# Layer 1 of a graph-and-expert network: weighting and adding an expert's output on two engines

## The chip, the cores and the metric

One Trainium2 chip, all eight of its cores. Each core works on 8 of the 64 graphs and never talks to another core. The metric is the device time in microseconds of the slowest core, the median of several executions. A profile is one execution, recorded on every core; its rows below are those of the slowest core.

## The reference, cut to what matters

The input is 64 graphs of 128 tokens with 128 features each, and an adjacency matrix for each graph. Two layers follow one another, each a graph step and then a mixture of experts, each on a layer norm of its input and added to it:

```python
x = x + L0_gnn(layernorm(x), adj)        # all 128 tokens
x = x + L0_ffn(layernorm(x))             # 8 experts, the best two of each token, hidden width 256
x = x + L1_gnn(layernorm(x), adj)
x = x + L1_ffn(layernorm(x))             # 8 experts, hidden width 128
```

The graph step of layer 1 changes only the first 25 tokens of a graph (its node groups hold no others). The other 103 tokens are the untouched ones: they go from the first mixture of experts straight to the second. That second mixture computes, on the normalised tokens,

```python
out = tokens
for e in range(8):
    h = gelu(tokens @ w1[e] + b1[e])
    y = h @ w2[e] + b2[e]
    out = out + combine[:, e:e + 1] * y   # combine: the two routing weights of a token, else 0
```

so that each expert's output of a token is multiplied by one number of that token and added up over the experts.

## The kernel before, in words

Tokens lie on partitions. The work of the two mixtures is cut into 48 steps, one expert of one group of tokens each (`STEPS`, L34 to L36). Steps 0 to 23 are layer 0 (kind 0), three groups of 2, 2 and 4 graphs by eight experts. Steps 24 to 39 are layer 1 on the untouched tokens (kind 1): two groups of four graphs, 103 tokens of each graph on 103 partitions, so that one step has a tile of 103 x 512 (four graphs by 128 features). Steps 40 to 47 are layer 1 on the 25 touched tokens of all graphs (kind 2), packed four graphs to 100 partitions, a tile of 100 x 256.

A step runs through three engines. TensorE computes z, the first product, in three passes (`z_mm`, L735). ScalarE applies the gelu into a ring of eight hidden tiles (`gelu`, L364). TensorE computes y, the second product, into one of two PSUM banks (`y_mm`, L754; L766 waits until the step two before has been read out of the same bank, by the semaphore `acc_done`). VectorE then reads y from PSUM, multiplies each graph's 128 columns by the token's weight for this expert and adds them to the result: `acc` (L500), one instruction per graph (L515), in two halves that each count `acc_done` up by one. In kind 1 the result is `out_r`, and a step has four such instructions. The first is preceded by `residual` (L463) on GpSimd (POOL in the rows), which sets `out_r` to the tokens plus their normalised form, and by `b2add` (L521), which adds the mixed second biases.

The rest of the program, layer norms, routing (`pick`, L593, here called the score step: it takes the best two experts and their softmax weights, the `share` of a token), the graph steps and splits of weights, is put beside the steps by hand-written lists, one for each engine: `PE_PLACES`, `ACT_PLACES`, `DVE_PLACES` (L68 to L104). An entry names a piece of work, its group, and the step and part behind which it stands in that engine's program. Every engine works strictly in the order of its program. VectorE reads step i's y in turn i + 3 of its loop (L722 to L727). So `score2`, the routing of the touched tokens, at (40, 2), stands behind the `acc` of step 37, and the `acc` of steps 38 and 39 stands behind `score2`.

`POOL_PLACES` (L114) is a list too, but all its entries stand before the loop (step -1): POOL runs small pieces one behind the other, each when its input is ready. They are the power functions of layer norms (`stats…`, L453, output `rstd`) and routing (`score…`, L472, output `power`, which the score step waits for at L630), and the residuals (`res…`, L466). POOL has no part in the steps.

SyncE issues all large transfers. At the end of its program (L349 to L357) it waits for `acc_done` of the last step of each kind 1 group and stores that group's `out_r` (103 rows of 2 KB, L352), then waits for step 47 and stores `out_c` (100 rows, L355), and at last waits until all three stores have landed.

Of the kernel before, what the change touches and what calls it, by code (L numbers as in the profile page):

```python
# [8 lines left out]
ALU = mybir.AluOpType  # L9
# [3 lines left out]
P = 128  # L13
# [3 lines left out]
E = 8  # L17
# [10 lines left out]
REST = P - CORE  # L28
# [15 lines left out]
Z_RING = 3  # L44
HID_RING = 8
Y_RING = 2
T = 512

PIECE = 512
# [57 lines left out]
def spread(places):  # L107
# [12 lines left out]
]  # L120
PE_BESIDE, ACT_BESIDE, DVE_BESIDE = spread(PE_PLACES), spread(ACT_PLACES), spread(DVE_PLACES)
POOL_BESIDE = spread(POOL_PLACES)
# [4 lines left out]
def run_beside(steps, beside, i, part):  # L127
    for step, n in beside.get((i, part), ()):
        steps[step](n)
# [13 lines left out]
def ms(m):  # L143
    return slice(m * PACK, (m + 1) * PACK)
# [10 lines left out]
def program(nc, a, outs):  # L155
    ctx = ExitStack()
    with ctx:
        def sb(name, shape, dt=F32):
            return ctx.enter_context(nc.sbuf_tensor(name, shape, dt))
# [48 lines left out]
        x2 = sb("x2", [P, B, P])  # L208
        x2c = sb("x2c", [P, PACKS, P])
        x3c = sb("x3c", [P, PACKS, P])  # L210
        out_r = sb("out_r", [P, B, P])
        out_c = sb("out_c", [P, PACKS, P])

# [56 lines left out]
        def hid0_bank(n, c):  # L270
# [3 lines left out]
            warm_set pool_consts supp_t_zero gate_w_hi gate_w_lo eps_done w_hi_done w_lo_done  # L274
            fuse_step fuse_d fuse_pow fuse_done
            adj_done x_b2_done agg0_ps agg0_done hid0_ps hid0_done x1_ps x1_done
            score_b_done z_ready gelu_done y_done acc_done
            block_eye deg_step deg_pow dinv_done block_row_done norm_ps norm_t_done tok_ps norm_tok_done
            agg1_ps agg1_done hid1_ps hid1_b_done hid1_done supp_t_ps supp_t_done supp_ps supp_done
            conv_ps conv_b_done conv_done fuse_ps x3c_done""".split()  # L280
# [11 lines left out]
        def wide(ap, dim, n):  # L292
            return ap.unsqueeze(dim).to_broadcast([*ap.shape[:dim], n, *ap.shape[dim:]])

        def flat(ap):
            return ap.rearrange("p b d -> p (b d)")
# [13 lines left out]
        @block_ctx.sync  # L310
        def _(sp):
            def load_group(n):
                at = slice(FROM[n] // 2, (FROM[n] + SIZES[n]) // 2)
                count = SIZES[n] // 2
                sp.dma_start(x_in[:, gs(n), :].rearrange("p (q b) d -> p q (b d)", q=count),
                             a["x"][at].rearrange("q p d -> p q d")).then_inc(x_loaded[n], 16)
                sp.dma_start(adj[:, gs(n), :].rearrange("p (q b) d -> p q (b d)", q=count),
                             a["adj"][at].rearrange("q p d -> p q d")).then_inc(adj_loaded[n], 16)

            def load_piece(i):  # L320
                sp.dma_start(stage[:, i, :], a["e_w"][i]).then_inc(w_loaded[i], 16)

            load_group(0)
            sp.dma_start(gnn0[:, :], a["gnn0"]).then_inc(s["gnn0_loaded"], 16)
            load_group(1)
            load_piece(0)
            load_piece(W1_PIECES)
            load_piece(1)
            load_group(2)
            load_piece(W1_PIECES + 1)  # L330
            load_piece(2)
            load_piece(W1_PIECES + 2)
            load_piece(3)
            load_piece(W1_PIECES + 3)
            sp.dma_start(b2_diag[:, :, :], a["b2_diag"]).then_inc(s["b2_loaded"], 16)
            sp.dma_start(block[:, :, :], a["block"]).then_inc(s["block_loaded"], 16)
            sp.dma_start(middle[:, :], a["middle"]).then_inc(s["middle_loaded"], 16)
            load_piece(4)
            load_piece(5)
            sp.dma_start(late_in[:, :], a["late"]).then_inc(s["late_loaded"], 16)  # L340
            load_piece(W1_PIECES + 4)
            load_piece(W1_PIECES + 5)
            for n in range(GROUPS):
                sp.wait_ge(s["acc_done"], 2 * L0_END[n])
                sp.wait_ge(ex[0]["b2_done"], n + 1)
                for b in range(FROM[n], FROM[n] + SIZES[n]):
                    at = b % PACK * CORE
                    sp.dma_start(x2c[at:at + CORE, b // PACK, :], x2[REST:P, b, :]).then_inc(x2c_loaded[b // PACK], 16)
            for m in range(PACKS):  # L349
                sp.wait_ge(s["acc_done"], 2 * L1_END[m])  # L350
                sp.wait_ge(ex[1]["b2_done"], m + 1)
                sp.dma_start(outs[0][:, ms(m), :], out_r[0:REST, ms(m), :]).then_inc(stored[m], 16)  # L352
            sp.wait_ge(s["acc_done"], 2 * len(STEPS))
            sp.wait_ge(ex[2]["b2_done"], 1)
            sp.dma_start(outs[1], out_c[0:PACKED, :, :]).then_inc(stored[PACKS], 16)  # L355
            for n in range(PACKS + 1):
                sp.wait_ge(stored[n], 16)  # L357
# [89 lines left out]
        @block_ctx.gpsimd  # L447
        def _(pool):
            def rstd_pow(k, n):
                at = ln_groups[k][n]  # L450
                r = ln_rows[k]
                pool.wait_ge(ln[k]["var"], n + 1)
                nc.gpsimd.tensor_tensor(rstd[k][0:r, at], var_eps[k][0:r, at], pow_half[0:r, 0:at.stop - at.start], ALU.pow)\  # L453
                    .then_inc(ln[k]["rstd"], 1)

            def x_b2_add(n):
                pool.wait_ge(ln[0]["normed"], n + 1)
                if n == 0:
                    pool.wait_ge(s["gnn0_loaded"], 16)
                nc.gpsimd.tensor_tensor(x_in[:, gs(n), :], x_in[:, gs(n), :], wide(g0_b2[:, :], 1, SIZES[n]), ALU.add)\  # L460
                    .then_inc(s["x_b2_done"], 1)

            def residual(k, n, dst, src, norm):  # L463
                at, r = groups[k][n], ROWS[k]
                pool.wait_ge(ln[norm]["normed"], n + 1)
                nc.gpsimd.tensor_tensor(dst[0:r, at, :], src[0:r, at, :], normed[norm][0:r, at, :], ALU.add)\  # L466
                    .then_inc(ex[k]["res"], 1)

            def soft_pow(k, n):
                at, r = groups[k][n], ROWS[k]  # L470
                pool.wait_ge(ex[k]["soft_d"], n + 1)
                nc.gpsimd.tensor_tensor(power[k][0:r, at], pow_base[0:r, 0:at.stop - at.start], exponent[k][0:r, at], ALU.pow)\  # L472
                    .then_inc(ex[k]["soft_e"], 1)

            nc.gpsimd.memset(pow_half[:, :], -0.5).then_inc(s["pool_consts"], 1)
            nc.gpsimd.memset(pow_base[:, :], 2.718281828459045).then_inc(s["pool_consts"], 1)
            nc.gpsimd.memset(supp_t[:, :, :], 0.0).then_inc(s["supp_t_zero"], 1)
            pool.wait_ge(s["pool_consts"], 2)
            def degree_pow(_):
                pool.wait_ge(s["deg_step"], 3)  # L480
                nc.gpsimd.tensor_tensor(raised[:, :], safe_degree[:, :], pow_half[:, 0:PAIRS], ALU.pow)\
                    .then_inc(s["deg_pow"], 1)

            def fuse_exp(_):
                pool.wait_ge(s["fuse_d"], 1)
                nc.gpsimd.tensor_tensor(fw[2][:, :], pow_base[:, 0:5], fw[1][:, :], ALU.pow).then_inc(s["fuse_pow"], 1)

            steps = {"stats0": lambda n: rstd_pow(0, n), "stats1": lambda n: rstd_pow(1, n),
                     "stats2": lambda n: rstd_pow(2, n), "stats3": lambda n: rstd_pow(3, n),
                     "stats4": lambda n: rstd_pow(4, n), "norm0": x_b2_add, "degree": degree_pow, "fuse_w": fuse_exp,  # L490
                     "score1": lambda n: soft_pow(1, n), "score2": lambda n: soft_pow(2, n),
                     "res1": lambda n: residual(1, n, out_r, x2, 3), "res2": lambda n: residual(2, n, out_c, x3c, 4)}
            run_beside(steps, POOL_BESIDE, -1, 0)

        @block_ctx.vector
        def _(dve):
            V = nc.vector
            accumulated = [0]

            def acc(i, part):  # L500
                kind, n, e = STEPS[i]
                r, g = ROWS[kind], BLOCKS[kind][n]
                if i:
                    dve.wait_ge(s["acc_done"], 2 * i - 1 + part)
                if part == 0:
                    dve.wait_ge(s["y_done"], i + 1)
                    if e == 0 and kind:
                        dve.wait_ge(ex[kind]["res"], n + 1)
                    if e == 0:
                        dve.wait_ge(ex[kind]["rows"], n + 1)  # L510
# [9 lines left out]

            def b2add(k, n):  # L521
                at, r = groups[k][n], ROWS[k]
                begun = (0, L0_END[-1], L1_END[-1])[k] + n * E
                assert accumulated[0] != 2 * begun + 1
                if accumulated[0] > 2 * begun:
# [513 lines left out]
```

## Time and profile before

| what | us |
|---|---|
| time, median of 3 runs (135.72 to 139.01) | 135.81 |
| time of the profiled execution | 136.45 |
| its span on the slowest core, first to last instruction | 134.7 |
| spans of the eight cores | 132.7 to 134.7 |
| TensorE busy, VectorE busy, POOL busy in that span | 124.0, 92.2, 21.1 |

The time of an execution is the span of its slowest core and 1.75 us around it (136.45 less 134.7). Times in the rows count from the start of the span. A busy time says that an engine had work, not that the work set the end.

### The profile page before, as it was taken

The page shows a single profiled execution, that of the slowest core. Times are in us where ns is not written, and L with a number is a line of the kernel's source. Part 1 is how long each engine was busy: PE and PEld are TensorE (multiplying, and loading weights), DVE is VectorE, ACT ScalarE, POOL GpSimd, SP SyncE. Part 2 cuts the span into 40 slices and gives each one's busy share as a digit, 9 for nine tenths or more (in the row PEclk, how much of TensorE's full clock was granted, in tenths as well). Part 3 has the DMA queues.
Part 4 walks back from the last instruction along what each step waited for, and adds up shares of the span by engine and source line. Part 5 has one row for each costly group of instructions (what it writes and reads, how often), then busy time and mean ns, then how long its engine had stood idle before and what let it go on. Part 6 is the DMA issues. An engine that isn't in the chain of part 4 may idle for free.

```text
span 134.7 us, 2583 instructions; the slowest of 8 cores (132.7 to 134.7 us)
## 1 busy us (share of the span) xinstructions
PE 124.0 (92%) x891; PEld 109.4 (81%) x891; DVE 92.2 (68%) x384; ACT 52.9 (39%) x106; POOL 21.1 (16%) x29
## 2 busy tenths in 40 slices
PE   6995998999999999999999999999999999988820
PEld 4673796869999998898969999698997999886810
DVE  0626589968967753766566386799998379988830
ACT  4042436563646654645425423216040433332400
POOL 2235023060300000015111030025110002220000
PEclk9999599999999999999999999999999999999996
DMA  4899999300000000000000000000000000000010
GB/s 109 172 298 297 305 353 312 110 0 0 5 0 2 8 5 0 0 6 4 5 0 0 0 0 0 7 13 0 2 0 5 0 12 26 25 5 2 22 47 24
DMA packets 4186, 7.34 MB, mean 55 GB/s; under 512 B 436, under 2 KB 2016, under 8 KB 4046
## 3 DMA queue, kind: packets, MB, share of 16 engines
q1 hardware_dynamic: 4030, 7.09, 17.4%
q10 hardware_dynamic: 144, 0.10, 0.4%
q8 instruction: 7, 0.11, 0.3%
q14 instruction: 5, 0.04, 0.1%
HBM read 6.56 MB, written 0.52 MB: 53 GB/s over the span
## 4 chain that ended last, share of the span: by engine, by line
PE 81%; DVE 6%; DMA 5%; issue 2%; ACT 1%; SPq 1%; POOL 1%; DVEq 0%
PE y L772 34%; PE z L750 8%; PE z L752 8%; PE z L751 8%; DMA x_in<-in_x 5%; PE pb L795 2%; PE y L919 2%; PE pa L844 2%; PE pc L885 2%; DVE out_c L515 1%; PE pb L802 1%; PE pb L844 1%; PE pc L802 1%; PE pc L876 1%; PE pb L876 1%
## 5 line engine op out<-in xcount | busy, mean ns | idle before, releaser
L772 PE MATMUL y<-stage,hid 128*128 128x128 f32 (+2 forms) x416 | 59.1, 277 | 0.5 <-DVE out_c L515 0.5
L772 PEld LDWEIGHTS y<-stage,hid 128*128 128x128 f32 (+2 forms) x416 | 52.6, 182 | 6.6 <-issue 4.1
L371 ACT ACTIVATE hid<-z,tiny 128x256 f32<-128x256 f32 (+3 forms) x72 | 38.3, 543 | 36.2 <-PE z L752 36.1
L515 DVE SCALAR_TENSOR_TENSOR x<-y,chosen,x 128x128 f32<-128x128 f32 x64 | 19.3, 345 | 15.4 <-PE y L772 14.8
L750 PE MATMUL z<-xt_hi,w_hi 128*128 128x256 f32 (+3 forms) x72 | 29.1, 404 | 0.0
L752 PE MATMUL z<-xt_hi,w_lo 128*128 128x256 f32 (+3 forms) x72 | 23.0, 320 | 0.0
L751 PE MATMUL z<-xt_lo,w_hi 128*128 128x256 f32 (+3 forms) x72 | 23.0, 320 | 0.0
L515 DVE SCALAR_TENSOR_TENSOR out_r<-y,share,out_r 103x128 f32<-103x128 f32 x64 | 18.0, 343 | 3.4 <-PE y L772 2.5
L453 POOL TENSOR_TENSOR rstd<-var_eps,pow_half 128x2 f32<-128x2 f32 (+4 forms) x11 | 9.0, 815 | 71.4 <-DVE var_eps L556 71.4
L752 PEld LDWEIGHTS z<-xt_hi,w_lo 128*128 128x128 f32 x72 | 13.6, 188 | 0.7
L750 PEld LDWEIGHTS z<-xt_hi,w_hi 128*128 128x128 f32 x72 | 13.8, 191 | 0.5 <-issue 0.3
L751 PEld LDWEIGHTS z<-xt_lo,w_hi 128*128 128x128 f32 x72 | 13.8, 192 | 0.1
L919 PE MATMUL y<-warm 128*128 128x256 bf16 x55 | 9.9, 346 | 1.1 <-DVE warm L720 1.1
L919 PEld LDWEIGHTS y<-warm 128*128 128x128 bf16 x55 | 6.6, 123 | 3.3 <-DVE warm L720 1.1
L515 DVE SCALAR_TENSOR_TENSOR out_c<-y,share,out_c 100x128 f32<-100x128 f32 x16 | 4.7, 345 | 1.1 <-PE y L772 0.7
L562 DVE TENSOR_SCALAR normed<-x,mean_var,rstd 128x128 f32<-128x128 f32 (+1 forms) x16 | 4.5, 340 | 0.8 <-POOL rstd L453 0.8
L551 DVE BATCH_NORM_STATS2 stats<-x_in 128x6 f32<-128x128 f32 x8 | 1.8, 282 | 4.7 <-DMA x_in<-in_x 4.7
L472 POOL TENSOR_TENSOR power<-pow_base,exponent 103x4 f32<-103x4 f32 (+1 forms) x3 | 2.7, 909 | 14.9 <-DVE exponent L612 14.9
L688 DVE TENSOR_TENSOR w_lo<-stage,w_hi 128x512 fp32r<-128x512 f32 x6 | 4.1, 686 | 0.9 <-ACT w_hi L362 0.9
L362 ACT ACTIVATE xt_hi<-pa 128x412 fp32r<-128x412 f32 (+1 forms) x3 | 1.4, 470 | 7.7 <-PE pa L815 7.7
L362 ACT ACTIVATE w_hi<-stage 128x512 fp32r<-128x512 f32 x6 | 3.7, 621 | 0.9 <-DMA stage<-in_e_w 0.9
L795 PE MATMUL pb<-agg_t,gnn 128*128 128x256 f32 (+1 forms) x8 | 3.9, 572 | 0.1
(166 smaller groups left out, 133.4 us busy)
## 6 DMA issues: line engine op xcount, KB each, us to landing
stage<-in_e_w SPq DMA_DIRECT2D x12, 256.0 KB, 9.1
late_in<-in_late SPq DMA_DIRECT2D x1, 1408.0 KB, 12.9
out_rest<-out_r SPq DMA_DIRECT2D x2, 206.0 KB
gnn<-in_gnn SPq DMA_DIRECT2D x1, 320.0 KB, 5.5
x_in<-in_x SPq DMA_DIRECT2D x2, 128.0 KB, 4.5
adj<-in_adj SPq DMA_DIRECT2D x2, 128.0 KB, 4.4
x_in<-in_x SPq DMA_DIRECT2D x1, 256.0 KB, 8.8
adj<-in_adj SPq DMA_DIRECT2D x1, 256.0 KB, 9.0
```

The lines of the kernel that those rows point to most:

```text
L362: return nc.scalar.activation(dst, src, ACT.Copy)
L371: nc.scalar.activation(hid[:, q % HID_RING, 0:w], z[q % Z_RING][:, 0:w], ACT.Gelu, bias=bias)\
L453: nc.gpsimd.tensor_tensor(rstd[k][0:r, at], var_eps[k][0:r, at], pow_half[0:r, 0:at.stop - at.start], ALU.pow)\
L515: last = V.scalar_tensor_tensor(out=dst[0:r, b, :], in0=y[i % Y_RING][0:r, j * P:(j + 1) * P], scalar=weights_of[kind][0:r, b, e:e + 1], i ...
L562: last = V.tensor_scalar(normed[k][0:r, b, :], src[0:r, b, :], mean_var[k][0:r, b, 0:1], rstd[k][0:r, b:b + 1], ALU.subtract, ALU.mult)
L688: V.tensor_tensor(w_lo[:, at], stage[:, i, :], w_hi[:, at].bitcast(F32), ALU.subtract)\
L750: mm(dst, w_hi[:, cols], xt_hi[kind][:, span], start=True, stop=False)
L751: mm(dst, w_hi[:, cols], xt_lo[kind][:, span], start=False, stop=False)
L752: mm(dst, w_lo[:, cols], xt_hi[kind][:, span], start=False, stop=True).then_inc(s["z_ready"], 1)
L772: last = mm(y[i % Y_RING][0:r, j * P:(j + 1) * P], hid[:, q % HID_RING, j * r:(j + 1) * r], stage[:, piece, at:at + P], start=(c == 0), st ...
L795: mm(hid0_bank(n, c)[:, 0:g], g0_w1[:, c * P:(c + 1) * P], agg0_t[:, 0:g], start=True, stop=True)\
L919: mm(y[1][:, 0:2 * P], warm[:, 0:P], warm[:, :], start=True, stop=True)
```

## The change

A step of kind 1 is split. VectorE makes one product of the whole tile, y times the weights, into an SBUF tile `weighted` (a ring of two), and counts `acc_done` up by two at once; nothing is left for the second half. POOL adds `weighted` to `out_r` and counts a new semaphore, `added`. POOL runs these 16 additions in a loop over the steps, so seven of its small pieces get a place in that loop. VectorE waits for `added` before it writes a tile of the ring again, and SyncE's stores of `out_r` wait for `added`. Kinds 0 and 2 stay as they are.

```diff
+WEIGHTED_RING = 2
 POOL_PLACES:
-    ("stats3", 1, -1, 0), ("res1", 1, -1, 0), ("stats2", 1, -1, 0), ("score1", 1, -1, 0), ("stats4", 0, -1, 0),
-    ("res2", 0, -1, 0), ("score2", 0, -1, 0),
+    ("stats3", 1, 24, 0), ("res1", 1, 26, 0), ("stats2", 1, 26, 0), ("score1", 1, 29, 0), ("stats4", 0, 34, 0),
+    ("res2", 0, 35, 0), ("score2", 0, 38, 0),
...
+        weighted = sb("weighted", [P, WEIGHTED_RING, T])
...
 sync:
             for m in range(PACKS):
-                sp.wait_ge(s["acc_done"], 2 * L1_END[m])
+                sp.wait_ge(s["added"], (m + 1) * E)
                 sp.wait_ge(ex[1]["b2_done"], m + 1)
...
 gpsimd:
             run_beside(steps, POOL_BESIDE, -1, 0)
+            for i in range(L0_END[-1], L1_END[-1]):
+                _, m, e = STEPS[i]
+                k = i - L0_END[-1]
+                run_beside(steps, POOL_BESIDE, i, 0)
+                if e == 0:
+                    pool.wait_ge(ex[1]["b2_done"], m + 1)
+                if k:
+                    pool.wait_ge(s["added"], k)
+                pool.wait_ge(s["acc_done"], 2 * i + 2)
+                nc.gpsimd.tensor_tensor(flat(out_r[0:REST, ms(m), :]), flat(out_r[0:REST, ms(m), :]),
+                                        weighted[0:REST, k % WEIGHTED_RING, :], ALU.add).then_inc(s["added"], 1)
...
 vector:
+            def weigh(i):
+                _, m, e = STEPS[i]
+                k = i - L0_END[-1]
+                dve.wait_ge(s["y_done"], i + 1)
+                dve.wait_ge(ex[1]["rows"], m + 1)
+                if k >= WEIGHTED_RING:
+                    dve.wait_ge(s["added"], k - WEIGHTED_RING + 1)
+                V.tensor_tensor(weighted[0:REST, k % WEIGHTED_RING, :].rearrange("p (b d) -> p b d", b=PACK),
+                                y[i % Y_RING][0:REST, :].rearrange("p (b d) -> p b d", b=PACK),
+                                wide(share[1][0:REST, ms(m), e], 2, P), ALU.mult).then_inc(s["acc_done"], 2)
...
 in acc:
-                if i:
+                if i and kind != 1:
                     dve.wait_ge(s["acc_done"], 2 * i - 1 + part)
+                if kind == 1:
+                    if part == 0:
+                        weigh(i)
+                    return
```

## Rows read from the trace of the kernel before

**Rows 1.** The page: busy time of each engine, and the chain that ended last.
```profile
PE 124.0 (92%) x891; PEld 109.4 (81%) x891; DVE 92.2 (68%) x384; ACT 52.9 (39%) x106; POOL 21.1 (16%) x29
...
PE 81%; DVE 6%; DMA 5%; issue 2%; ACT 1%; SPq 1%; POOL 1%; DVEq 0%
```

**Rows 2.** Waits: engine line <- what it waited for, us in total, times, longest.
```profile
PE y L772 <- DVE out_c L515: 0.5, 1, 0.5
...
SPq L357 <- DMA out_core<-out_c: 4.3, 1, 4.3
```

**Rows 3.** Timeline of SyncE: start us, us, what; the second and third store.
```profile
123.38 0.26 SPq L352 DMA_DIRECT2D out_rest<-out_r  x1
129.58 0.29 SPq L355 DMA_DIRECT2D out_core<-out_c  x1
```

**Rows 4.** Stretches of time: busy time of each engine, clock, DMA share of 16, GB/s.
```profile
130.00:131.00 1.00, 0.00 (x0) 0.00 (x0) 0.00 (x0) 0.00 (x0) 0.00 (x0) 1.00 0.28 87
132.50:133.50 1.00, 0.00 (x0) 0.00 (x0) 0.00 (x0) 0.00 (x0) 0.00 (x0) 0.50 0.06 25
133.50:134.00 0.50, 0.00 (x0) 0.00 (x0) 0.00 (x0) 0.00 (x0) 0.00 (x0) 0.50 0.05 16
```

**Rows 5.** Groups of instructions by shape: count, busy us, mean ns of one, idle before.
```profile
L515 DVE SCALAR_TENSOR_TENSOR out_r<-y,share,out_r 103x128 f32<-103x128 f32 x64 | 18.0, 343 | 3.4 <-PE y L772 2.5 <-DVE out_r L515 0.7
L668 DVE TENSOR_TENSOR norm_t<-pa,dinv 128x512 f32<-128x512 f32 x1 | 0.7, 692 | 0.0
L466 POOL TENSOR_TENSOR out_r<-x,normed 103x512 f32<-103x512 f32 x2 | 2.5, 1270 | 5.3 <-DVE normed L562 5.3
```

**Rows 6.** Timeline of VectorE, 113 to 123.5 us: start us, us, instructions.
```profile
113.45 1.13 DVE L515 SCALAR_TENSOR_TENSOR out_r<-y,share,out_r 103x128 f32<-103x128 f32 x4
114.50 0.59 DVE L562 TENSOR_SCALAR normed<-x3c,mean_var,rstd 100x128 f32<-100x128 f32 x2
115.01 2.15 DVE L515 SCALAR_TENSOR_TENSOR out_r<-y,share,out_r 103x128 f32<-103x128 f32 x8
117.08 0.35 DVE L590 TENSOR_TENSOR xt_lo<-pb,xt_hi 128x200 fp32r<-128x200 f32 x1
117.58 1.13 DVE L515 SCALAR_TENSOR_TENSOR out_r<-y,share,out_r 103x128 f32<-103x128 f32 x4
118.62 0.18 DVE L606 TENSOR_REDUCE score<-pb 100x16 f32<-100x32 f32 x1
...
120.53 0.18 DVE L633 TENSOR_TENSOR second<-chosen,power 100x16 f32<-100x16 f32 x1
...
121.20 2.15 DVE L515 SCALAR_TENSOR_TENSOR out_r<-y,share,out_r 103x128 f32<-103x128 f32 x8
```

**Rows 7.** Timeline of POOL, the same stretch.
```profile
113.63 0.69 POOL L453 TENSOR_TENSOR rstd<-var_eps,pow_half 100x2 f32<-100x2 f32 x1 [15.62 <-DVE var_eps L556]
115.17 0.73 POOL L466 TENSOR_TENSOR out_c<-x3c,normed 100x256 f32<-100x256 f32 x1 [0.85 <-DVE normed L562]
119.35 0.70 POOL L472 TENSOR_TENSOR power<-pow_base,exponent 100x2 f32<-100x2 f32 x1 [3.45 <-DVE exponent L612]
```

**Rows 8.** Timeline of TensorE: y of steps 36 and 37.
```profile
114.79 1.04 PE L772 MATMUL y<-stage,hid 128*103 128x128 f32 x8
116.44 1.04 PE L772 MATMUL y<-stage,hid 128*103 128x128 f32 x8
```

**Rows 9.** Timelines of POOL and VectorE: a hand-over from one to the other.
```profile
61.13 1.17 POOL L486 TENSOR_TENSOR fw<-pow_base,fw 128x5 f32<-128x5 f32 x1
...
62.33 0.16 DVE L701 TENSOR_REDUCE fw_col<-fw 128x1 f32<-128x5 f32 x1 [0.62 <-POOL fw L486]
```

**Rows 10.** Timelines of POOL and VectorE early on: two additions of one shape.
```profile
7.31 0.73 POOL L460 TENSOR_TENSOR x_in<-x_in,gnn 128x256 f32<-128x256 f32 x1 [1.74 <-DMA gnn<-in_gnn]
10.96 0.90 POOL L460 TENSOR_TENSOR x_in<-x_in,gnn 128x256 f32<-128x256 f32 x1 [0.72 <-DVE normed L562]
...
10.79 0.48 DVE L572 SCALAR_TENSOR_TENSOR adj<-tiny,eps_col,adj 128x256 f32<-128x256 f32 x1
```

More of the change, by code:

```diff
@@ L276, in program @@
             adj_done x_b2_done agg0_ps agg0_done hid0_ps hid0_done x1_ps x1_done
-            score_b_done z_ready gelu_done y_done acc_done
+            score_b_done z_ready gelu_done y_done acc_done weighted added
             block_eye deg_step deg_pow dinv_done block_row_done norm_ps norm_t_done tok_ps norm_tok_done
@@ L522, in b2add @@
                 at, r = groups[k][n], ROWS[k]
+                assert k != 1 or accumulated[0] <= 2 * (L0_END[-1] + n * E)
                 begun = (0, L0_END[-1], L1_END[-1])[k] + n * E
```

## The prediction, as it was put on record

> **What bounds the kernel now.** I read the page first. TensorE is busy 92% of the span and holds 81% of the chain that ended last; VectorE, which the change relieves, has 68% and 6%, and POOL, which gets the new work, was busy 21.1 us of 134.7 [rows 1]. Next the waits between engines: over the whole span TensorE's second products waited for VectorE once, 0.5 us, and that in the touched tokens, which the change leaves alone [rows 2]. So up to about 117 us TensorE sets the pace, and a shorter instruction on VectorE there shortens nothing. What the change is worth must be read in the tail.
>
> The tail has two branches. One is the computation of the touched tokens: their routing on VectorE (the score step, 118.6 to 121.3), which TensorE waits for, then eight short steps, and the store of `out_c`, issued at 129.58 [rows 3]. The chain and SyncE's wait (4.3 us for `out_core`, [rows 2]) name this branch as the end. The view by stretches of time contradicts them. The reader is to look at the last column: from 132.5 to 133.5, with all compute engines idle, something still moves 25 GB/s at a DMA share of 0.06, one engine of sixteen; it runs out before 134.0 (16 GB/s in that last half microsecond) [rows 4], and the span ends at 134.7. At 25 GB/s, 206 KB (103 rows of 2 KB) take 8.2 us. That is the store of the second `out_r`, issued at 123.38: a slow transfer that starts late. The `out_c` store is the faster one, 87 GB/s for both together at 130 to 131, with a share of 0.28 [rows 4]; its 100 KB are through by then but for what stands behind the other on its engine. The span ends 11.3 us after its issue, so the end hangs on when `out_r` is complete, at VectorE's last addition of step 39 (121.20 + 2.15 = 123.35 [rows 6]), and not on the touched tokens.
>
> The Trainium skill bears on this in "DMA: Bandwidth & Descriptors", section "Why a DMA increments its semaphore by 16 and not by 1": a copy is spread over the largest number of engines, up to 16, that divides the slowest dimension on both sides. 103 is a prime, so one engine by that rule; the trace's 0.06 of 16 agrees.
>
> **The change part by part, and the sum.** *VectorE.* 64 instructions of 343 ns go, four to a step; a step's four take 1.13 and eight take 2.15 [rows 5, 6]. In their place come 16 products of 103 x 512 from PSUM with a weight spread along the features. The same operation in the same form, PSUM times a spread column, is in the trace once: 692 ns [rows 5]. The upper bound is the 1.13 of the four instructions it replaces; I take 0.69, since operation, source and size agree. The steps' VectorE work falls from 18.0 to 11.1 us. Ahead of the tail this is hidden under TensorE, as it was.
>
> *POOL.* It gets 16 additions of 103 x 512 in SBUF. It does that operation now, in `residual`: 1270 ns [rows 5]. One slower case gives the upper bound: of two additions of 128 x 256 one took 0.73 and one 0.90, the latter while VectorE read two SBUF operands [rows 10]; 1.27 x 0.90/0.73 = 1.57. VectorE's product reads PSUM and SBUF, so I take 1.27. "GPSIMD Engine Reference" of the Trainium skill, section "Elementwise — side-by-side cycle accounting", speaks against the move: it has POOL about twice as slow in a two-input addition. Here it is 1.27 against 0.69, which agrees.
>
> *New waits.* POOL's small pieces now stand behind additions, and VectorE's product of step i waits for the addition of step i-2. Hand-overs: VectorE to POOL 0.08 (115.17 against 114.50 + 0.59); POOL to VectorE 0.03 (61.13 + 1.17 = 62.30, then 62.33), taken as 0.04; POOL on its own semaphore between these, 0.06 as an estimate [rows 6, 7, 9]. On VectorE an instruction that waits for nothing starts 0.08 ahead of its predecessor's end (114.50 against 114.58). Now the tail, in time of the old span:
>
> - The product of step 34 takes 113.45 to 114.14. POOL's rstd ends at 114.32 as before [rows 7], the norm follows at 114.36 (0.14 earlier), the product of 35 runs 114.87 to 115.56.
> - POOL: addition 34 from 114.32 to 115.59; the residual of the touched tokens, 0.73 [rows 7], to 116.32; addition 35 to 117.59; addition 36 from 117.65 to 118.92.
> - y of step 36 ends at 115.83, of 37 at 117.48 [rows 8]. The product of 36 runs 115.93 to 116.62 and `xt_lo` comes 0.5 earlier than 117.08, so the scores are ready. The product of 37 waits for the ring: addition 35 + 0.04 = 117.63, to 118.32. The score step starts at 118.24, not 118.62: **0.38 gained.**
> - The routing's power function stands at (38, 0), behind addition 37. That runs 118.98 to 120.25, so the power runs to 120.95, where it ended at 120.05 [rows 7]. VectorE's `second`, which needs it, goes from 120.53 to 120.99: **the gain is gone and 0.46 lost.**
> - The product of step 38 starts at 121.66 (121.20 + 0.46) and ends at 122.35, that of 39 at 122.96. Additions: 38 from 122.43 to 123.70, 39 from 123.76 to 125.03. The store is issued at about 125.06, where it was 123.38: **1.68 later.**
>
> The shares account for it: 0.46 from the late power, and 3.29 us from the end of the share (121.74) to the last addition (125.03), against 2.07 (121.28 to 123.35): 1.22, as two additions on POOL stand behind the last products.
>
> *What else moves.* The touched tokens come 0.46 later: `out_c` issues at about 130.0. It stays hidden, since the other store then has more than 4 us to run. The seven moved pieces of POOL cost nothing else I can find. TensorE's y of step i waits for the product of step i-2, which is earlier; only the products of 28 and 37 are held by the ring, by 0.3 and 0.1, and TensorE comes back to that bank only behind another y and z. The first group's store also moves, with 15 us to spare. If TensorE's cover were gone, a late product would cost its lateness in each step.
>
> Sum: span 134.7 + 1.68 = 136.4; with the 1.75 around it 138.1 for the profiled execution (136.45 before). That execution lies 0.64 above the median; all cores run the same tail, so I carry the 1.7 to the median: **137.5 us**, 1.2% slower. The own range of this case is 137.0 to 138.2, from hand-overs and overlaps of 0.04 to 0.1 over some eight links.
>
> **The rivals.**
>
> *POOL's additions are stretched.* At 1.57 each, and the residual at 0.90, the chain above reads: addition 35 ends at 118.36, 37 at 121.62, the power at 122.32, the share at 123.11, addition 39 at 127.00: 3.65 later, 139.5. It decides from about 1.43 an addition on (2% is 2.7 us, 1.0 above the forecast, over six additions). For it: the 0.90, and that the score step is made of short operations on two SBUF operands while additions 36 and 37 run. Against: the two residuals of this very shape took 1270 on average and ran in VectorE's busy stretches, and score operations move few elements. The Trainium skill names the mechanism ("GPSIMD Engine Reference", section "Key points": the two engines share SBUF interfaces, with contention where VectorE has two SBUF inputs); rows 10 agree, and no row shows it for the operations of the tail.
>
> *Not slower: the computation sets the end.* If the chain is right and the end hangs on the touched tokens, the additions and the store are hidden; and if then POOL serves the power in time, all that remains is the score step 0.38 earlier: 135.4. It decides if `out_r`'s store lands before `out_c`'s. For it: chain and wait, which name `out_core`. Against: the 25 GB/s up to 133.5, one engine alone, when `out_c` had been seen to move on several [rows 4].
>
> *The power is not late.* If POOL's queue has drained before the score step, the share comes 0.38 earlier and only the 1.22 counts: 0.84, 136.7. It takes additions under about 1.1 us; no row has that.
>
> *The change does less than it says*, that is the product takes 1.13: the chain above, worked again with 1.13, has the share at 122.08 and addition 39 ending at 125.81: 2.46 later, 138.3. The 692 ns row speaks against it.
>
> **How the numbers follow.** Forecast 0.69, stretched additions 0.13, not slower 0.08, power in time 0.06, dear product 0.04. The range, 136.3 to 139.0, holds the forecast, the late or early power, the dear product and the lower part of the stretched additions; left out are the not-slower case and stretches above 1.5, some 0.17. A measurement of this kernel tells about 2% from no change, 133.1 to 138.5. Faster by more: 0.02 (a part of the not-slower case that I can't work out). Slower by more: 0.17 (stretched, dear product, the forecast's upper edge for the rest). Within: 0.81.
>
> **What would show it.** In the changed profile: products of about 690 ns and additions of about 1270 on lines of their own; `second` waiting some 0.9 us for POOL's `power`; the second `out_rest` issued 1.7 us later behind POOL's last addition, with a 25 GB/s tail to the end; TensorE's busy time as before. Wrong would be: additions above 1.4; a store that ends ahead of `out_core`; TensorE waiting for the products before 117 us; or an unchanged span.

## The result, and the profile after

The changed kernel takes 142.77 us (142.58 to 154.78, median of 4) beside 135.78 of the kernel before on the same chip: ratio 1.054, 95% interval 1.0473 to 1.0608. It is slower, by 7.0 us, where 1.7 were forecast; 142.8 lies above the range. The rows below are of an execution of 142.67 us; its slowest core has a span of 140.9, its fastest 136.8. Ratios, here and below, leave out executions disturbed on one die and medians do not, so a median can lie off its ratio.

The page, to be read against [rows 1]: busy time of each engine, the TensorE clock in 40 slices (tenths of full speed), the chain that ended last.

```profile
PE 126.8 (90%) x891; PEld 113.2 (80%) x891; DVE 92.0 (65%) x336; ACT 52.7 (37%) x106; POOL 41.4 (29%) x45
...
PEclk9999999999999999999999999999975799996896
...
PE 68%; DVE 14%; DMA 4%; POOL 3%; issue 3%; ACT 2%; SPq 1%; DVEq 0%; ACTq 0%
```

The row of the clock in the page of the kernel before, on its slowest core:

```profile
PEclk9999599999999999999999999999999999999996
```

VectorE's busy time has not fallen (92.0, was 92.2), though the products take 10.8 us in place of 18.0: something gave 7 us back. VectorE's part of the chain went from 6% to 14%.

The waits of TensorE, to [rows 2]: for the share (step 42), for the norm (step 29) and for the relu of the graph step, `hid` (step 33). For the share it waited 0.5 us before (last line); the other two are new:

```profile
PE pb L864 <- DVE share L667: 1.5, 1, 1.5
PE pa L844 <- DVE normed L591: 1.4, 1, 1.4
...
PE pc L914 <- DVE hid L705: 0.5, 1, 0.5
```

```profile
PE pb L835 <- DVE share L638: 0.5, 1, 0.5
```

The groups of instructions, to [rows 5]; the first two are the two halves of the change:

```profile
L505 POOL TENSOR_TENSOR out_r<-out_r,weighted 103x512 f32<-103x512 f32 x16 | 20.3, 1271 | 15.2 <-DVE weighted L520 14.7
...
L520 DVE TENSOR_TENSOR weighted<-y,share 103x512 f32<-103x512 f32 x16 | 10.8, 687 | 8.2 <-issue 5.1 <-PE y L801 2.0 <-POOL out_r L505 0.7
...
L591 DVE TENSOR_SCALAR normed<-x,mean_var,rstd 103x128 f32<-103x128 f32 x8 | 3.7, 527 | 0.0
...
L705 DVE TENSOR_SCALAR hid<-hid 128x424 f32<-128x424 f32 x2 | 2.2, 1114 | 0.1
...
L646 DVE TENSOR_TENSOR ranked<-reaches,tiny 100x16 f32<-100x16 f32 x1 | 1.1, 1140 | 0.0
```

1271 and 687 ns are as forecast. The other rows are instructions that the change does not touch. Before, they read:

```profile
L562 DVE TENSOR_SCALAR normed<-x,mean_var,rstd 103x128 f32<-103x128 f32 x8 | 2.2, 339 | 0.0
...
L676 DVE TENSOR_SCALAR hid<-hid 128x424 f32<-128x424 f32 x2 | 0.8, 383 | 0.1
...
L617 DVE TENSOR_TENSOR ranked<-reaches,tiny 100x16 f32<-100x16 f32 x1 | 0.2, 177 | 0.0
```

What they have in common is seen in the two timelines side by side (start, duration). VectorE, the routing of the touched tokens, to [rows 6]:

```profile
121.88 0.69 DVE L520 TENSOR_TENSOR weighted<-y,share 103x512 f32<-103x512 f32 x1 [0.71 <-POOL out_r L505]
...
122.71 0.24 DVE L639 MAX8 sorted_scores<-score 100x8 f32<-100x8 f32 x2
...
123.35 1.14 DVE L646 TENSOR_TENSOR ranked<-reaches,tiny 100x16 f32<-100x16 f32 x1
124.52 0.18 DVE L647 SCALAR_TENSOR_TENSOR order<-exceeds,ranked 100x16 f32<-100x16 f32 x1
...
125.37 0.17 DVE L662 TENSOR_TENSOR second<-chosen,power 100x16 f32<-100x16 f32 x1
...
125.94 0.17 DVE L667 TENSOR_TENSOR share<-picked,per_total 100x16 f32<-100x16 f32 x1
```

POOL in the same stretch, to [rows 7]:

```profile
120.48 3.98 POOL L505 TENSOR_TENSOR out_r<-out_r,weighted 103x512 f32<-103x512 f32 x3
124.41 0.71 POOL L474 TENSOR_TENSOR power<-pow_base,exponent 100x2 f32<-100x2 f32 x1
126.95 2.61 POOL L505 TENSOR_TENSOR out_r<-out_r,weighted 103x512 f32<-103x512 f32 x2 [1.84 <-DVE weighted L520]
```

`ranked`, 16 elements on each partition, starts at 123.35 and ends at 124.49, when POOL's third addition ends (120.48 + 3.98 = 124.46). The product from PSUM and MAX8, which run beside the additions too, have their usual length. `second` waits for nothing: the power ended at 125.12. From the end of the share (126.11) to that of POOL's last addition (129.56) it is 3.45 us.

The stretches of time (busy time of PE, PEld, DVE, ACT, POOL, then the granted clock). Core 5, the slowest:

```profile
104.20:107.60 3.40, 3.40 (x18) 3.40 (x16) 0.02 (x1) 0.00 (x0) 0.00 (x0) 0.50 0.00 0
107.60:111.00 3.40, 3.40 (x15) 3.33 (x16) 0.69 (x1) 1.62 (x3) 0.82 (x1) 0.50 0.00 0
...
128.10:131.50 3.40, 3.40 (x19) 3.40 (x18) 1.83 (x6) 0.94 (x3) 1.39 (x2) 0.50 0.02 5
```

Core 7, the fastest, in the first of these:

```profile
104.20:107.60 3.40, 3.40 (x31) 3.38 (x31) 0.69 (x1) 1.78 (x4) 0.60 (x1) 1.00 0.00 0
```

Behind the wait for the relu, and again behind the one for the share, TensorE on core 5 works at 0.50, the lower of its two levels (1.2 GHz), for 6.8 and then 3.4 us: 18 matmuls in 3.4 us where core 7 gets 31 through. At the matmuls that wait for the relu core 5 is 0.86 us behind core 7 (103.68 and 102.82), at the one that waits for the share 4.11 (126.17 and 122.06): the 6.8 us at half the clock cost 3.25. Which core this strikes differs: core 7 has the same three waits (1.5, 1.4 and 0.5 us) and keeps its clock. Cores 0 and 1 stand at 0.81 from about 97 to 124 us and end at 140.0 and 140.3; no run here tells why. A fall behind a wait was there to be seen before the change: on the slowest core of the kernel before, TensorE waited 1.1 us for `adj` until 11.4 and then worked at 0.50 from 13 to 16 us (the 5 in its row of the clock).

The second store of `out_r`, to [rows 3], on core 5 and on core 7:

```profile
129.59 0.26 SPq L354 DMA_DIRECT2D out_rest<-out_r  x1
```

```profile
125.48 0.26 SPq L354 DMA_DIRECT2D out_rest<-out_r  x1
```

Both spans end 11.3 us behind it (140.9 and 136.8), as in [rows 3, 4].

### The profile page after: what moved, and what is told of

Same layout as the page of the kernel before. It is cut to its first block, busy times and chain, and to the rows that moved or that the text cites. A ratio compares the mean times of both kernels' runs of the same rounds, so it can differ in the third digit from the quotient of the medians.

```text
span 140.9 us, 2580 instructions; the slowest of 8 cores (136.8 to 140.9 us)
## 1 busy us (share of the span) xinstructions
PE 126.8 (90%) x891; PEld 113.2 (80%) x891; DVE 92.0 (65%) x336; ACT 52.7 (37%) x106; POOL 41.4 (29%) x45
## 4 chain that ended last, share of the span: by engine, by line
PE 68%; DVE 14%; DMA 4%; POOL 3%; issue 3%; ACT 2%; SPq 1%; DVEq 0%; ACTq 0%
PE y L801 28%; PE z L779 7%; PE z L781 7%; PE z L780 7%; DMA x_in<-in_x 4%; PE pc L914 3%; DVE normed L591 2%; DVE weighted L520 2%; POOL out_r L505 2%; PE pb L824 2%; PE y L948 1%; DVE out_c L543 1%; PE pb L831 1%; PE pa L873 1%; PE pb L873 1%
## 5 line engine op out<-in xcount | busy, mean ns | idle before, releaser
L801 PE MATMUL y<-stage,hid 128*128 128x128 f32 (+2 forms) x416 | 60.8, 282 | 0.5 <-DVE out_c L543 0.5
L801 PEld LDWEIGHTS y<-stage,hid 128*128 128x128 f32 (+2 forms) x416 | 54.8, 188 | 5.6 <-issue 3.1
L779 PE MATMUL z<-xt_hi,w_hi 128*128 128x256 f32 (+3 forms) x72 | 29.7, 412 | 0.0
L505 POOL TENSOR_TENSOR out_r<-out_r,weighted 103x512 f32<-103x512 f32 x16 | 20.3, 1271 | 15.2 <-DVE weighted L520 14.7
L781 PE MATMUL z<-xt_hi,w_lo 128*128 128x256 f32 (+3 forms) x72 | 23.6, 328 | 0.0
L520 DVE TENSOR_TENSOR weighted<-y,share 103x512 f32<-103x512 f32 x16 | 10.8, 687 | 8.2 <-issue 5.1
L948 PE MATMUL y<-warm 128*128 128x256 bf16 x55 | 9.0, 325 | 1.1 <-DVE warm L749 1.1
L591 DVE TENSOR_SCALAR normed<-x,mean_var,rstd 128x128 f32<-128x128 f32 (+1 forms) x16 | 6.0, 435 | 0.8 <-POOL rstd L455 0.8
L914 PE MATMUL pc<-hid,late_in 128*128 128x48 f32 (+3 forms) x20 | 4.5, 414 | 0.5 <-DVE hid L705 0.5
L914 PEld LDWEIGHTS pc<-hid,late_in 128*128 128x128 f32 x20 | 4.4, 308 | 0.7 <-DVE hid L705 0.7
(167 smaller groups left out, 142.8 us busy)
```

The lines of the kernel that those rows point to most:

```text
L505: nc.gpsimd.tensor_tensor(flat(out_r[0:REST, ms(m), :]), flat(out_r[0:REST, ms(m), :]), weighted[0:REST, k % WEIGHTED_RING, :], ALU.add).t ...
L520: V.tensor_tensor(weighted[0:REST, k % WEIGHTED_RING, :].rearrange("p (b d) -> p b d", b=PACK), y[i % Y_RING][0:REST, :].rearrange("p (b d ...
L591: last = V.tensor_scalar(normed[k][0:r, b, :], src[0:r, b, :], mean_var[k][0:r, b, 0:1], rstd[k][0:r, b:b + 1], ALU.subtract, ALU.mult)
L779: mm(dst, w_hi[:, cols], xt_hi[kind][:, span], start=True, stop=False)
L781: mm(dst, w_lo[:, cols], xt_hi[kind][:, span], start=False, stop=True).then_inc(s["z_ready"], 1)
L801: last = mm(y[i % Y_RING][0:r, j * P:(j + 1) * P], hid[:, q % HID_RING, j * r:(j + 1) * r], stage[:, piece, at:at + P], start=(c == 0), st ...
```

## The experiments

The theory after this reading: (A) while a POOL addition runs, VectorE's norms, relus and operations on two SBUF tiles are held until it ends; (B) TensorE waits for them, and on some cores its clock falls to half behind the wait; (C) the last addition, and with it the slow store, comes later. The rival is the forecast's own sum: only the late power and the last additions count.

**Additions without traffic.** All waits and the order stay; POOL computes a power of 103 x 5 (1.17 to 1.25 us) in each addition's place. It leaves out the 16 additions.

```diff
-nc.gpsimd.tensor_tensor(flat(out_r[0:REST, ms(m), :]), flat(out_r[0:REST, ms(m), :]),
-                        weighted[0:REST, k % WEIGHTED_RING, :], ALU.add)
+nc.gpsimd.tensor_tensor(quiet[0:REST, :], pow_base[0:REST, :], pow_base[0:REST, :], ALU.pow)
```

> Leaves out the 16 additions of the untouched tokens: POOL runs a power of 103 x 5 in place of each, about 1.17 us long (such a row took 1165 ns before), with almost no SBUF traffic; order, waits and ring stay as in the changed kernel. Theory (POOL's long additions hold back VectorE's instructions that read or write SBUF on both of its ways, such as the norm and the relu; TensorE then waits and its clock falls): the norm is back from 527 to 340 ns, TensorE no longer waits 1.4 us ahead of the transposes of step 29, the granted clock stays full on all cores until the end, and what is left is the late store: 137.3, between 136.8 and 137.8. Rival (the order of POOL's queue and the ring hold the chain): the same waits stay, 141 or more.

138.5 us, ratio 1.0199 (1.0108 to 1.0291), the median 0.7 above the expected range. The norms, one line on core 5 (min/median/max ns), are short again; and now `second` waits for the power, as the forecast had it (0.65 us in the routing of the touched tokens), and TensorE's wait for the share is 0.9 us, where it was 0.5 before and 1.5 in the changed kernel (both on core 6):

```profile
L592 DVE TENSOR_SCALAR normed<-x,mean_var,rstd x4: 335/340/341, 88.5 to 89.2; 103x128 f32<-103x128 f32 x4
```

```profile
119.09 0.17 DVE L663 TENSOR_TENSOR second<-chosen,power 100x16 f32<-100x16 f32 x1 [0.65 <-POOL power L475]
```

```profile
PE pb L865 <- DVE share L668: 0.9, 1, 0.9
```

In the execution profiled (137.01 us) all eight cores end at 134.2 to 134.7, some 1.5 behind the 132.7 to 133.3 of six cores of the kernel before (profiled elsewhere): that is the forecast's mechanism, near its 1.7. In each of the other three executions a single core ends at 136.3 to 136.9, the rest at 135.2 or before; the median is theirs, and no trace shows what held those cores. So the forecast's mechanism is worth 2% at most, and the additions' traffic, not POOL's being busy, the rest.

**Additions without the change.** The kernel before, and POOL adds 16 times into a spare tile that nobody reads; POOL's small pieces stand where the changed kernel has them.

```diff
+pool.wait_ge(s["acc_done"], 2 * i + 2)
+nc.gpsimd.tensor_tensor(spare[0:REST, 0, :], spare[0:REST, 0, :], spare[0:REST, 1, :], ALU.add)
```

> The kernel before, plus 16 additions of 103 x 512 on POOL into a spare tile that nobody reads, at the places and behind the waits that the changed kernel's additions have. VectorE keeps its four instructions a step, and the store does not wait for POOL. Theory (additions hold VectorE back): norms and relus of the untouched stage take 2 to 3 times as long, TensorE waits over 1 us at the transposes of step 29 and at the rows of step 42, the clock falls on several cores: 141, between 139 and 142.5, since only the store's two additions are missing. Rival (it is the new waits, product behind addition and store behind addition): 136, under 137.

141.05 us, ratio 1.0361 (1.0263 to 1.046). VectorE's old accumulations from PSUM keep their 341 ns, but this time `exceeds`, one instruction ahead of `ranked`, stands where an addition begins (POOL, then VectorE, core 4):

```profile
122.11 1.32 POOL L503 TENSOR_TENSOR spare<-spare 103x512 f32<-103x512 f32 x1 [0.17 <-POOL spare L503]
```

```profile
122.21 1.25 DVE L627 TENSOR_TENSOR exceeds<-score,sorted_scores 100x16 f32<-100x16 f32 x1
123.50 0.18 DVE L628 TENSOR_TENSOR ranked<-reaches,tiny 100x16 f32<-100x16 f32 x1
```

Additions that nobody waits for in the computation cost 3.6% by themselves, and `second` did not wait for the late power either: (A) holds. What is held depends on where an addition falls: the norms of `x` took 419 ns on average and the relus 416, less than expected, and at step 29 TensorE waited 0.5 us instead of over 1; it waited 1.0 for the share of the second untouched group and 1.5 at step 42.

**Halved additions.** Each addition in two of 103 x 256.

```diff
+for half in (slice(0, T // 2), slice(T // 2, T)):
+    nc.gpsimd.tensor_tensor(flat(out_r[0:REST, ms(m), :])[:, half], flat(out_r[0:REST, ms(m), :])[:, half],
+                            weighted[0:REST, k % WEIGHTED_RING, half], ALU.add).then_inc(s["added"], 1)
```

> The changed kernel, each addition of POOL cut into two of 103x256. Theory (a VectorE instruction between SBUF tiles is held until the POOL instruction that runs has ended, not for as long as POOL has work): no norm of the untouched tokens above 1.0 us (0.34 and the 0.65 of half an addition; the longest was 1.44), ranked at 0.4 to 0.85 (was 1.14); 141.5, from 140 to 143. Rival (held as long as POOL has additions to do, or slowed in proportion): the longest norm 1.3 or more, ranked 1.1 or more, 142.8 or above.

139.7 us, ratio 1.0312 (1.0294 to 1.033), 0.3 below the expected range. The longest norm is 883 ns, not 1435 (min/median/max, core 5), and in the routing two instructions are held for half as long each:

```profile
L592 DVE TENSOR_SCALAR normed<-x,mean_var,rstd x4: 337/820/883, 88.6 to 90.9; 103x128 f32<-103x128 f32 x4
```

```profile
120.06 0.61 DVE L647 TENSOR_TENSOR ranked<-reaches,tiny 100x16 f32<-100x16 f32 x1
120.70 0.65 DVE L648 SCALAR_TENSOR_TENSOR order<-exceeds,ranked 100x16 f32<-100x16 f32 x1
```

The hold lasts to the end of the POOL instruction that runs, not to the end of POOL's work. But shorter additions hold more instructions: the four norms took 2.63 us together, where whole additions had 2.61, and TensorE's waits for the share and the norm did not shrink. The relu's mean did, from 1114 ns:

```profile
PE pb L865 <- DVE share L668: 1.7, 1, 1.7
PE pa L845 <- DVE normed L592: 1.4, 1, 1.4
```

```profile
L706 DVE TENSOR_SCALAR hid<-hid 128x424 f32<-128x424 f32 x2 | 1.0, 479 | 0.1
```

TensorE no longer waits for the relu, and with that wait the early fall of the clock has gone: no core is below the full clock between 85 and 121 us.

**POOL only writes.** A memset of 103 x 1024 (956 ns) in place of each addition, which are left out.

```diff
+nc.gpsimd.memset(spare[0:REST, :, :], 0.0)
```

> The changed kernel with a POOL memset of 103x1024 into a spare tile in place of each addition, with the same order and waits: POOL writes SBUF and reads nothing. Leaves out the 16 additions. If what is shared is the way in for reads and the way out for writes, each for itself: instructions with one SBUF source that run two elements at a time (the norms) are held, mean above 0.45, and those with two SBUF sources (exponent, ranked) are not, 0.17 and 0.18; 139.5, from 138 to 141. Rival (only reads meet): norms 0.34, 138.5 or below. Rival (any of POOL's instructions holds both kinds): ranked above 0.5, 140 to 142.

135.92 us, ratio 1.0028 (1.0003 to 1.0052), 2 us below the expected range. The durations are the first theory's, the time is not:

```profile
L591 DVE TENSOR_SCALAR normed<-x,mean_var,rstd 103x128 f32<-103x128 f32 x8 | 2.8, 525 | 0.0
...
L646 DVE TENSOR_TENSOR ranked<-reaches,tiny 100x16 f32<-100x16 f32 x1 | 0.2, 175 | 0.0
```

Norms are held by POOL's writes; `ranked`, with two SBUF sources, ran beside a memset (117.23 to 118.18) and is not. The held norms cost TensorE a wait of 0.5 us here and the relus (672 ns) none, no core lost its clock between 85 and 128 us, and with 0.95 us a piece on POOL the power is only 0.4 late (`second` starts 0.67 behind `first`, 0.27 in the changed kernel).

**The clock.** Matmuls into unused PSUM banks ahead of TensorE's waits: at the norm (step 29) and the share (step 42), then also at the relu (step 33).

```diff
+("fill", 0, 29, 0), ("xt1", 1, 29, 0),
+("fill", 2, 33, 1), ("supp_t", 0, 33, 1),
+("fill", 1, 42, 0), ("rows2", 0, 42, 0),
...
+for _ in range((12, 13, 7)[k]):
+    mm((pb, pc, pc)[k][:, 0:2 * P], warm[:, 0:P], warm[:, :], start=True, stop=True)
```

> The changed kernel, with 12 matmuls of 256 columns into an unused PSUM bank ahead of the transposes of step 29 and 13 ahead of the rows of step 42, where TensorE stood idle 1.4 and 1.5 us. Theory (the clock falls because TensorE stands idle): the waits stay, but the granted clock stays full up to the last steps on most cores, and the time falls to that of the cores that kept their clock in the changed run, 136.8 and 1.75 around it: 139, between 138 and 140.5. Rival (the clock falls for another reason, such as the load on the chip): 142 to 144, the clock as low as before.

Two fillers missed: 139.98 to 146.46, median 144.61, no ratio, nearer to the rival than to the theory. In the execution profiled (143.07) no core fell behind the two filled waits, but core 0 fell to 0.50 behind the one left, for the relu (0.5 us), and ended last (141.2). With three:

> The changed kernel with matmuls into unused banks ahead of the three waits of TensorE (for the norm at step 29, for the relu of the graph step at step 33, for the share at step 42). Theory: no core falls to half the clock between 100 and 130, all cores end at 137.0 to 137.9, where the slowest of the changed kernel ended at 140.9; 139.3, from 138.5 to 140.3. Rival (the clock costs nothing, the fillers only add): 142 to 144.

140.42 us, ratio 1.0301 (1.0249 to 1.0353). In the execution profiled no core is below the full clock between 99 and 131 us. The slowest core, stretches as above:

```profile
104.00:112.00 8.00, 8.00 (x69) 7.87 (x68) 3.41 (x5) 2.83 (x5) 3.00 (x3) 1.00 0.01 1
...
123.00:131.00 8.00, 7.16 (x59) 6.05 (x57) 6.18 (x23) 2.41 (x7) 2.55 (x3) 1.00 0.02 5
```

The held norms are as long as ever (525 on average). So (B) costs 1.054 less 1.030, 2.4%. The time is 0.1 above the expected range, as one core ended at 138.8; in one of the six executions a core still ended at 140.0, with a mean clock of 0.966.

**One group alone.** POOL adds for one of the two groups of untouched tokens, VectorE accumulates the other as before.

```diff
+ON_POOL = (0,)    # the other kernel: (1,)
+pooled = kind == 1 and n in ON_POOL
```

> POOL adds only for the first group of untouched tokens (steps 24 to 31); the second group (32 to 39) is accumulated by VectorE as before. Theory (VectorE's instructions between SBUF tiles are held while an addition runs, TensorE waits for them and its clock falls after that): the held norms of steps 28 to 32 are here (four of them 2.6 us, against 1.1) and the relu of the graph step, ranked is back at 0.18; on a core with the full clock all that follows is 1.9 later than before, on a core that falls to half between 104 and 111 another 1.7 to 2: 138.0, from 137.0 to 139.5. Rival (the forecast's sum: only the late power and the last additions count, both in the second group): 135.8, no change.

141.84 us, ratio 1.0291 (1.0206 to 1.0376), which is 139.9 against the 135.96 of the kernel before, 0.4 above the expected range. In the execution profiled (143.08) six cores end at 134.3 to 135.1; core 0 ends at 140.7 and has this, behind the wait for the relu:

```profile
106.30:109.70 3.40, 3.40 (x17) 3.40 (x15) 0.24 (x1) 0.00 (x0) 0.00 (x0) 0.50 0.00 0
109.70:113.10 3.40, 3.40 (x15) 3.33 (x16) 0.69 (x1) 1.36 (x3) 0.38 (x1) 0.50 0.00 0
```

Not all of its lateness is the change's: its clock was at 0.60 from 13.4 to 16.8 us too, ahead of everything that the change touches. Core 3, which had such an early fall alone, ends at 136.6.

> POOL adds only for the second group of untouched tokens (steps 32 to 39); the first is accumulated by VectorE as before. Theory: norms of steps 28 to 31 back at 0.34 each; ranked held (about 1.1 against 0.18), share 1.1 to 1.5 late, the store 2.5 to 3 later on cores with the full clock, and on several cores half the clock between 123 and 131, at 1.7 more: 139.0, from 137.2 to 140.5. Rival (the forecast's sum): 137.5, with the power late by 0.9 and the full clock until 130.

139.01 us, ratio 1.0193 (1.0126 to 1.026). The norms are back and `ranked` is not; three cores lose their clock for 3.4 us between 122 and 128:

```profile
L598 DVE TENSOR_SCALAR normed<-x,mean_var,rstd 103x128 f32<-103x128 f32 x8 | 2.2, 340 | 0.0
...
L653 DVE TENSOR_TENSOR ranked<-reaches,tiny 100x16 f32<-100x16 f32 x1 | 1.1, 1136 | 0.0
```

The rival of no change for the first group falls: it holds no late power and no late store, and costs at least as much as the second (the intervals overlap).

**The store.** Each store of `out_r` as 96 and 7 rows, in the kernel before, in the changed one, and in the changed one with the three fillers.

```diff
-sp.dma_start(outs[0][:, ms(m), :], out_r[0:REST, ms(m), :]).then_inc(stored[m], 16)
+for rows in (slice(0, 96), slice(96, REST)):
+    sp.dma_start(outs[0][rows, ms(m), :], out_r[rows, ms(m), :]).then_inc(stored[m], 16)
```

> The kernel before, with each store of out_r cut in two, 96 rows and 7. Theory (the store of 103 rows runs on one DMA engine and ends last): the share rises over 0.3 in that stretch, the store lands before out_c's is issued, and the end hangs on out_c: 134.4, between 134.0 and 134.9. Rival (out_c's store ends last anyway): 135.8, no change beyond 0.3.

133.62 us, ratio 0.9825 (0.9747 to 0.9903): faster than both kernels, and 0.4 below the expected range. The second store, issued from 122.5 on behind the last addition, is nearly gone in the second of these slices (DMA share and GB/s last):

```profile
123.00:124.00 1.00, 1.00 (x12) 1.00 (x11) 0.65 (x3) 0.47 (x2) 0.00 (x0) 1.00 0.57 176
124.00:125.00 1.00, 1.00 (x12) 1.00 (x11) 0.71 (x4) 0.50 (x2) 0.00 (x0) 1.00 0.10 35
```

> The changed kernel, each store of out_r cut into 96 and 7 rows. If the end hangs on the store behind POOL's last addition (11.3 us from issue to end) and nothing else but the touched tokens stands behind it, the end comes with out_c, 2.3 us behind its issue (135.8 on the slowest core of the changed kernel): span 138.1, time 139.9, from 138.8 to 141.2. If the store was hidden: 142.8, no change.

139.61 us (138.98 to 142.03), as expected; no interval.

> The changed kernel with the three fillers and with the stores cut into 96 and 7 rows, so that neither the clock nor the slow store counts: out_c, issued at 130.2 to 132.1 with the fillers, ends 2.4 later; span 134.4, time 136.2, from 135.4 to 137.6. What is left against the kernel before with cut stores (133.6), some 2.6, is then VectorE's held instructions and the late power. Rival (fillers and stores don't add up, or something else takes the end): 138.5 or above.

135.37 us, ratio 0.9993 (0.9978 to 1.0009), a hair under its range: clock and store add up, and the changed kernel so repaired is as fast as the kernel before, not as fast as that kernel with cut stores. It is also the widest look at (B): in all ten executions every core has a mean clock of 0.993 or more (3.4 us at half the clock would take 0.013 off, an estimate from a span of 133), where without the fillers each of the five executions has a core at 0.975 or less.

> The kernel before, with the stores of out_r cut into 96 and 7 rows and that of out_c into 96 and 4. The end hangs on out_c, 2.3 us behind its issue in the version with only out_r cut; 96 rows spread over more engines: 133.3, from 132.7 to 133.9, ratio 0.981. Rival (the 2.3 us are fixed): 133.6.

133.7 us, ratio 0.9851 (0.9821 to 0.9882): no gain above the cut of `out_r` alone, as the rival had it.

## Why the forecast was wrong in size

The direction and the place of the end were right: product, addition, the slow store as the end of the span and its 11.3 us all came out as worked. The later store was sized about right: from the share to the last addition 3.45 us were measured, where 2.07 were before, 1.38 more for the 1.22 forecast. What failed is the step "Ahead of the tail this is hidden under TensorE". It rests on the sentence "VectorE's product reads PSUM and SBUF, so I take 1.27" and the rival behind it, and both ask only whether VectorE slows POOL. It does not (1271 ns). POOL slows VectorE, and not in the instruction that the change adds, but in those beside it: norms, the relu, the routing. That cost was put at nothing. TensorE needs exactly those instructions, at steps 29, 33 and 42, and nothing covers them; the sign that the forecast had named, TensorE waiting for the products, was the wrong one to watch. The step "the gain is gone and 0.46 lost", by the power, happened only where nothing was held: without the additions' traffic the share came 0.4 later to TensorE. In the changed kernel the hold of `ranked` came first (1.14 us, where 0.18 were), and the power was in time behind it. The ring, priced at 0.1 us at the product of step 37, held it for 0.7.

The Trainium skill states the rule, on a page that I had not drawn on: "SBUF — State Buffer", section "Who interferes with whom". VectorE's second SBUF interface is GpSimd's too; an instruction in a mode that uses both, or with two SBUF inputs (the latter only against a GpSimd instruction that reads), and a GpSimd instruction lock each other out for a whole instruction, and the first to start wins. The runs agree where they can tell: norms are held beside additions and beside memsets (527 and 525 ns), `ranked` beside additions alone (1140 and 175 ns), the hold lasts as long as POOL's instruction. That VectorE holds POOL when it starts first is not shown, unless by the 0.90 us of [rows 10]. The runs show one limit: the powers of 103 x 5, 1.2 us each, held nothing (norms 340 ns).

The second thing left out was the clock. The forecast priced no clock at all, though the core that it was read from had a fall; the change opens waits in TensorE's work, and with the same waits filled the loss is gone.

The ladder, each ratio to the kernel before on the same chip:

| kernel | ratio | what the step is |
|---|---|---|
| changed | 1.054 | |
| with three fillers | 1.030 | clock: 2.4% |
| and cut stores | 0.999 | slow store: 3.1% |
| kernel before with cut stores | 0.983 | what VectorE and POOL's queue delay: 1.7% |
| kernel before | 1 | its own slow store: 1.8% |

Of the 5.4% the clock is 2.4, the store's later start 1.3 (3.1 less 1.8) and the delayed computation 1.7. In us of 135.6 that is 3.3, 1.8 and 2.3, where the forecast had none, 1.22 and 0.46. These are differences of ratios whose own intervals are 0.2 to 0.8% to a side, so each is good to about 1% (1.4 us). The clock's 3.3 is borne out by the 3.25 read off cores 5 and 7 above.

Of the rivals, "POOL's additions are stretched" named the right contention in the wrong direction. "The power is not late" comes nearest in the memset kernel, whose POOL instructions are under its 1.1 us: 0.4 late, and 0.3% in time.

What stays open: why a wait of the same length costs one core its clock and not another, and what set cores 0 and 1 to 0.81. The runs show only that with the three waits filled and the stores cut no core fell in ten executions.

## What to carry to other kernels

Work that moves to GpSimd is paid for by VectorE's instructions that run beside it: list the norms and relus between SBUF tiles and the operations on two SBUF tiles, and see which of them TensorE waits for; each may last as long as one GpSimd instruction more. Shorter GpSimd instructions hold each of them for less, but hold more of them: halved, they freed the relu and not the norms. Putting them where VectorE reads PSUM suggests itself; no run here tries it. And a wait of TensorE is not priced by its length alone: here a wait of 0.5 us was followed, on the slowest core, by 6.8 us at half the clock, which cost 3.25.

## What the runs showed of the hardware that was not expected

- A VectorE instruction of 16 elements on each partition took 1.14 us in place of 0.18 beside POOL's addition, a norm of 128 elements up to 1435 ns in place of 340; POOL's additions took 1271 ns, the same shape in the kernel before 1270. MAX8, with one SBUF source, kept its length beside them (0.24 us for two).
- Beside POOL's memsets the norms were held (525 ns on average, up to 1153) and `ranked` was not (175).
- The granted clock fell to 0.50 for 3.4 or 6.8 us at a time, on some cores, behind waits of TensorE of 0.5 us (relu) and 1.5 us (share); with fillers in the three waits and cut stores on no core in ten executions.
- 103 rows by one store moved 25 GB/s at the end [rows 4] and took the span to 11.3 us behind the issue; cut into 96 and 7 rows, up to 176 GB/s, and 2.2 us off the time.
